# Order of the first loads, the diagonal of the decay, and two banks for the first batch's context tiles

### What is the reference?

```python
def attention(x):                       # x: (4, 256, 256), on layernorm(x); 32 heads of 8
    xx = shift_by_one_token(x) - x
    xk, xv, xr, xg = (x + xx * maa for maa in (maa_k, maa_v, maa_r, maa_g))
    r, k, v, g = xr @ Wr.T, xk @ Wk.T, xv @ Wv.T, silu(xg @ Wg.T)
    w, u = exp(-exp(time_decay)), faaaa
    # per head: weight of token j for token i: w**(i-j-1) if i > j, u if i == j, 0 otherwise
    y = chunked(r @ k * w_mat) @ v + r @ state * w**i
    return (group_norm(y) * gamma + beta) * g @ Wo.T

def context(query, kv):                 # kv: (4, 1601, 256), 16 heads of 16
    k, v = split(kv @ Wkv.T); k = where(k > 0, k + 1, exp(k))
    kv_sum, k_sum = sum_s(k_s * v_s), sum_s(k_s)
    return (q @ kv_sum / (q @ k_sum + 1e-6)) * sigmoid(query @ Wg.T + bg) @ Wo.T

x = x + attention(layernorm(x))
x = x + context(layernorm(x), ctx)
x = x + experts(layernorm(x))           # then four more blocks, which the change leaves alone
...
```

### Which lines change?

The first load of x brings batch 0 alone; the rest of x, `gamma`, `beta`, `sum_mask`, `bg_row` and the four weights of the back part go under a semaphore of their own, `late_in`, which is waited for later. The loads of the decay table are reordered. SyncE issues the second context and the first experts' weights only after TensorE's third projection. TensorE's first wait is for x and `ident` alone. The diagonal bonus becomes a product of GpSimd into the tile `att` and one wide addition on VectorE, which also takes over the multiplication by `strict`. ScalarE takes its two exponentials of the table earlier in its program, the first ahead of the copy of the transposed norm. Batch 0's odd context tiles go into `chain_bank`, and TensorE's waits on features move accordingly.

```diff
--- before.py
+++ after.py
@@ -111,7 +111,7 @@
         gate, a_sb, aT = sb("gate", [P, TOK, DIM]), sb("a_sb", [P, TOK, DIM]), sb("aT", [P, KT, SEQ])
         den = sb("den", [P, TOK * 16])
 
-        const_in, decay_in, x_in = sig("a_const_in"), sig("a_decay_in"), sig("x_in")
+        const_in, decay_in, x_in, late_in = sig("a_const_in"), sig("a_decay_in"), sig("x_in"), sig("a_late_in")
         weights_in, kv_weights_in, ctx_in = sig("a_weights_in"), sig("kv_weights_in"), [sig(f"ctx_in{n}", 16) for n in range(2)]
         zeroed, logw_ready, decay_arg, decay_exp, decay_strict, decay_ready = (sig("a_" + n) for n in (
             "zeroed", "logw_ready", "decay_arg", "decay_exp", "decay_strict", "decay_ready"))
@@ -144,25 +144,34 @@
         def x_of(i):
             return x_all[:, TOK * i:TOK * (i + 1), :]
 
-        decay_list = [(logw, d["time_decay"].partition_broadcast(P)), (delta, d["delta"]), (strict, d["strict"]), (diag, d["diag"]),
-                      (faaaa, d["faaaa"].partition_broadcast(P)), (logw_col, d["decay_col"]), (token_row, d["token_row"]),
-                      (token_left, d["token_left"])]
-        consts_list = [(maa[n], d["maa_" + n]) for n in "krvg"] + [(mask8, d["mask8"]), (blk8, d["blk8"]), (sum_mask, d["sum_mask"]), (bg_row, d["bg_row"]),
-                       (gamma, d["gamma"].partition_broadcast(P)), (beta, d["beta"].partition_broadcast(P))]
+        decay_list = [(logw, d["time_decay"].partition_broadcast(P)), (logw_col, d["decay_col"]), (delta, d["delta"]), (token_left, d["token_left"]),
+                      (token_row, d["token_row"]), (faaaa, d["faaaa"].partition_broadcast(P)), (diag, d["diag"]), (strict, d["strict"])]
+        consts_list = [(maa[n], d["maa_" + n]) for n in "krvg"] + [(mask8, d["mask8"]), (blk8, d["blk8"])]
+        late_list = [(gamma, d["gamma"].partition_broadcast(P)), (beta, d["beta"].partition_broadcast(P)), (sum_mask, d["sum_mask"]), (bg_row, d["bg_row"])]
+        LATE_WEIGHTS = ("WoT", "XWqT", "XWgT", "XWoT")
+        late_loads = len(late_list) + 1 + len(LATE_WEIGHTS)
+
+        def context_bank(i, p):
+
+            return chain_bank if i == 0 and p % 2 else ctx_bank
 
         with nc.Block() as block:
             @block.sync
             def _(sp):
-                sp.dma_start(x_all[:], d["x"].rearrange("b (j p) c -> p (b j) c", p=P)).then_inc(x_in.sem, 16)
+                sp.dma_start(x_of(0), d["x"][0].rearrange("(j p) c -> p j c", p=P)).then_inc(x_in.sem, 16)
                 sp.dma_start(ident[:], d["ident"]).then_inc(x_in.sem, 16)
                 for t, src in decay_list:
                     sp.dma_start(t[:], src).then_inc(decay_in.sem, 16)
                 for t, src in consts_list:
                     sp.dma_start(t[:], src).then_inc(const_in.sem, 16)
+                for t, src in late_list:
+                    sp.dma_start(t[:], src).then_inc(late_in.sem, 16)
+                sp.dma_start(x_all[:, TOK:, :], d["x"][1:].rearrange("b (j p) c -> p (b j) c", p=P)).then_inc(late_in.sem, 16)
 
                 def load_ctx(i):
                     sp.dma_start(ctxT[i % 2][:, :, :], d["ctxT"][i].rearrange("(k p) s -> p k s", p=P)).then_inc(ctx_in[i % 2].sem, 16)
 
+                sp.wait_ge(*proj_psum(0, 3))
                 load_ctx(1)
                 for n in range(2):
                     load_expert(sp, d, landing, expert_in, n)
@@ -204,10 +213,8 @@
                                        logw[:, heads].unsqueeze(2).to_broadcast([P, 16, P]), ALU.mult).then_inc(decay_arg.sem, 1)
                 for e in range(KT):
                     heads = slice(e * 16, (e + 1) * 16)
-                    pool.wait_ge(decay_exp.sem, e + 1)
-                    pool.tensor_tensor(decay[:, heads, :], decay[:, heads, :], strict[:].unsqueeze(1).to_broadcast([P, 16, P]),
-                                       ALU.mult).then_inc(decay_strict.sem, 1)
-                pool.wait_ge(const_in.sem, 16 * len(consts_list))
+                    pool.tensor_tensor(att[:, e, :, :], diag[:].unsqueeze(1).to_broadcast([P, 16, P]),
+                                       faaaa[:, heads].unsqueeze(2).to_broadcast([P, 16, P]), ALU.mult).then_inc(decay_arg.sem, 1)
                 pool.wait_ge(tables_ready.sem, 4)
                 for i in range(BATCH):
                     fold_gate(i)
@@ -220,13 +227,13 @@
             @block.scalar
             def _(act):
                 def load(name):
-                    act.dma_start(w[name][:], d[name].rearrange("(k p) n -> p k n", p=P)).then_inc(
-                        (kv_weights_in if name == "XWkvT" else weights_in).sem, 16)
+                    done = kv_weights_in if name == "XWkvT" else late_in if name in LATE_WEIGHTS else weights_in
+                    act.dma_start(w[name][:], d[name].rearrange("(k p) n -> p k n", p=P)).then_inc(done.sem, 16)
 
                 for name in ("WkT", "WrT", "WvT", "WgT", "XWkvT"):
                     load(name)
                 act.dma_start(ctxT[0][:, :, :], d["ctxT"][0].rearrange("(k p) s -> p k s", p=P)).then_inc(ctx_in[0].sem, 16)
-                for name in ("WoT", "XWqT", "XWgT", "XWoT"):
+                for name in LATE_WEIGHTS:
                     load(name)
                 steps = [0]
 
@@ -244,11 +251,11 @@
 
                     m, s = rows(p), p % 2
                     act.wait_ge(*ctx_psum(i, p + 1))
-                    step(act.activation(k_neg[0:m, s, :], ctx_bank[0:m, 0:DIM], ACT.Relu, scale=-1.0))
+                    step(act.activation(k_neg[0:m, s, :], context_bank(i, p)[0:m, 0:DIM], ACT.Relu, scale=-1.0))
                     n = i * CTILES + p - 2
                     if n >= 0:
                         act.wait_ge(kv_added.sem, n + 1)
-                    act.copy(v_ones[0:m, s, :, 0:P], ctx_bank[0:m, DIM:].rearrange("p (a b) -> p a b", a=KT)).then_inc(v_ones_ready.sem, 1)
+                    act.copy(v_ones[0:m, s, :, 0:P], context_bank(i, p)[0:m, DIM:].rearrange("p (a b) -> p a b", a=KT)).then_inc(v_ones_ready.sem, 1)
                     act.activation(k_exp[0:m, s, :], k_neg[0:m, s, :], ACT.Exp, scale=-1.0).then_inc(k_exp_ready.sem, 1)
 
                 def keep_projections(i):
@@ -326,10 +333,13 @@
                     act.wait_ge(decay_arg.sem, e + 1)
                     act.activation(decay[:, e * 16:(e + 1) * 16, :], decay[:, e * 16:(e + 1) * 16, :], ACT.Exp).then_inc(decay_exp.sem, 1)
 
+                decay_part(0)
                 for i in range(BATCH + 1):
                     j, front, back = i - 1, i < BATCH, i >= 1
                     if front:
                         transposed_norm(i)
+                    if i == 0:
+                        decay_part(1)
                     if back:
                         square(j)
                     if back and not front:
@@ -338,13 +348,9 @@
                     if front:
                         context(i, 0)
                         keep_projections(i)
-                    if i == 0:
-                        decay_part(0)
                     if front:
                         context(i, 1)
                         gate_tanh(i)
-                    if i == 0:
-                        decay_part(1)
                     if back:
                         keep_zT(j)
                     if back and not front:
@@ -411,6 +417,8 @@
 
                 def first_norm(i):
 
+                    if i == 1:
+                        dve.wait_ge(late_in.sem, 16 * late_loads)
                     norm_stats(x_of(i), 0).then_inc(first_stats.sem, 1)
                     dve.wait_ge(*first_stats(i, 1))
                     norm_sums(0)
@@ -432,7 +440,7 @@
                     dve.wait_ge(*k_exp_ready(i, p + 1))
                     if n >= 0:
                         dve.wait_ge(kv_added.sem, n + 1)
-                    dve.scalar_tensor_tensor(k_feat[0:m, s, :], ctx_bank[0:m, 0:DIM], 0.0, k_exp[0:m, s, :],
+                    dve.scalar_tensor_tensor(k_feat[0:m, s, :], context_bank(i, p)[0:m, 0:DIM], 0.0, k_exp[0:m, s, :],
                                              ALU.max, ALU.add).then_inc(k_feat_ready.sem, 1)
 
                 def shift_and_mix(i):
@@ -551,17 +559,21 @@
                 dve.wait_ge(zeroed.sem, 6)
                 first_norm(0)
                 dve.wait_ge(const_in.sem, 16 * len(consts_list))
-                dve.tensor_scalar(gamma[:], gamma[:], 0.5 * HD ** 0.5, None, ALU.mult).then_inc(tables_ready.sem, 1)
-                dve.tensor_scalar(beta[:], beta[:], 0.5, None, ALU.mult).then_inc(tables_ready.sem, 1)
-                dve.wait_ge(tables_ready.sem, 4)
+
+                def scale_gamma():
+
+                    dve.wait_ge(late_in.sem, 16 * late_loads)
+                    dve.tensor_scalar(gamma[:], gamma[:], 0.5 * HD ** 0.5, None, ALU.mult).then_inc(tables_ready.sem, 1)
+                    dve.tensor_scalar(beta[:], beta[:], 0.5, None, ALU.mult).then_inc(tables_ready.sem, 1)
 
                 def decay_part(e):
 
+                    heads = decay[:, e * 16:(e + 1) * 16, :]
```

(42 more changed lines are left out.)

### Where does the old version spend its time?

One profiled execution on the slowest core, in us unless ns is written; L12 is line 12 of the kernel. 1 busy time (PEld: TensorE's weight loads), 2 busy tenths in 40 slices (PEclk: granted clock), 3 DMA queues, 4 the chain that ended last, 5 costly groups with the idle time before them and its releaser, 6 DMA issues.

```text
span 1392.9 us, 20408 instructions
## 1 busy us (share of the span) xinstructions
PE 1158.8 (83%) x7136; PEld 748.5 (54%) x7136; DVE 817.0 (59%) x1724; ACT 593.2 (43%) x1123; POOL 267.3 (19%) x245
## 2 busy tenths in 40 slices
PE   3789898876989999995748779887998879988886
PEld 2355555543868888884423435353555436543355
DVE  2745545434567777775438746775665756666622
ACT  2232423222365555552412456544643546445630
POOL 3300000002445555532500022001300013000000
PEclk9899999975999999997867999999899999998998
DMA  9010100002111111101261233322232133223000
GB/s 311 2 48 1 48 1 1 1 0 69 46 46 46 46 46 46 39 27 62 71 104 51 36 87 85 89 37 54 83 55 82 37 65 87 43 82 51 15 8 8
DMA packets 63787, 73.71 MB, mean 53 GB/s; under 512 B 12265, under 2 KB 50346, under 8 KB 63682
## 3 DMA queue, kind: packets, MB, share of 16 engines
q1 hardware_dynamic: 60962, 68.09, 19.1%
q10 hardware_dynamic: 2720, 4.26, 0.9%
HBM read 59.69 MB, written 12.46 MB: 52 GB/s over the span
## 4 chain that ended last, share of the span: by engine, by line
PE 20%; DVE 12%; issue 12%; DMA 3%; SPq 3%; ACT 1%; POOL 1%; DVEq 0%; POOLq 0%; ACTq 0%
DVE chunk_max L1960 7%; PE c_bank L2234 3%; PE c_bank L2220 3%; PE c_bank L2045 3%; PE c_bank L2196 3%; PE c_bank L2128 2%; PE c_bank L2140 2%; PE c_bank L2178 1%; SPq L1563 1%; DMA q_stack<-max_row 1%; DMA q_parts<-q_part 1%; DVE c_den L1987 1%; PE c_bank L2151 1%; SPq L1580 1%; DMA c_ctxT<-in_ctxT 1%
## 5 line engine op out<-in xcount | busy, mean ns | idle before, releaser
L1790 ACT ACTIVATE probs<-c_bank 128x512 f32<-128x512 f32 x384 | 224.3, 599 | 298.4 <-PE c_bank L2220 295.5
L1960 DVE TENSOR_REDUCE chunk_max<-c_bank 128x1 f32<-128x512 f32 (+1 forms) x512 | 264.2, 567 | 148.3 <-PE c_bank L2196 146.6
L2196 PE MATMUL c_bank<-k_stack,q_stack 96*128 96x512 bf16 (+1 forms) x512 | 173.7, 366 | 43.4 <-DVE chunk_max L1960 23.0
L2220 PE MATMUL c_bank<-q_stack,k_stack 99*128 99x256 bf16 (+1 forms) x832 | 161.1, 285 | 33.3 <-DMA q_stack<-max_row 21.8
L2220 PEld LDWEIGHTS c_bank<-q_stack,k_stack 99*128 99x128 bf16 (+1 forms) x832 | 74.3, 102 | 122.0 <-issue 39.5
L2234 PE MATMUL c_bank<-probs,c_v 128*32 128x256 f32 (+1 forms) x1664 | 119.8, 404 | 3.2 <-ACT c_den L1779 1.8
L2196 PEld LDWEIGHTS c_bank<-k_stack,q_stack 96*128 96x128 bf16 x512 | 52.1, 103 | 116.0 <-DVE chunk_max L1960 76.2
L998 PE MATMUL b_bank<-lnT_hi,w_hi 128*128 128x512 f32 x256 | 105.0, 410 | 7.4 <-DVE h_full L1232 6.7
L999 PE MATMUL b_bank<-lnT_lo,w_hi 128*128 128x512 f32 x256 | 102.8, 402 | 0.0
L1000 PE MATMUL b_bank<-lnT_hi,w_lo 128*128 128x512 f32 x256 | 102.7, 401 | 0.0
L1049 POOL TENSOR_TENSOR h_lo<-h_full,h_hi 128x512 fp32r<-128x512 f32 x64 | 85.8, 1341 | 68.3 <-ACT h_hi L1096 68.3
(11 more groups left out here) (277 smaller groups left out, 2159.8 us busy)
## 6 DMA issues: line engine op xcount, KB each, us to landing
k_stack<-k_parts SPq DMA_DIRECT2D x96, 128.0 KB, 4.3
k_parts<-k_part SPq DMA_DIRECT2D x24, 384.0 KB, 3.0
c_ctxT<-in_ctxT SPq DMA_DIRECT2D x5, 1601.0 KB, 6.8
k_stack<-k_parts SPq DMA_DIRECT2D x96, 72.1 KB, 2.6
landing<-in_gateT SPq DMA_DIRECT2D x8, 512.0 KB, 3.8
landing<-in_upT SPq DMA_DIRECT2D x8, 512.0 KB, 4.7
landing<-in_downT SPq DMA_DIRECT2D x8, 512.0 KB, 5.7
a_ctxT<-in_ctxT SPq DMA_DIRECT2D x2, 1601.0 KB, 9.8
```

What stands on the lines that cost most here:

```text
L1790: act.activation(probs[:, (g * PAIRS + b) % 2, t % 4].rearrange("p t s -> p (t s)"), score_bank(g, t)[:], ACT.Exp).then_inc(prob_ready.sem, 1)
L1960: dve.tensor_reduce(chunk_max[:, u % (2 * GROUP), c:c + 1], bank[MAX_BANKS[n % 3]][:, 0:width(c)], AX.X, ALU.max).then_inc(max_read.sem, 1)
L2196: pe.matmul(bank[MAX_BANKS[n % 3]][:, 0:width(c)], q_stack[0:STACK, g * GROUP + h, j * P:(j + 1) * P], k_stack[0:STACK, g % 2, h, c * CHUN ...
L2220: last = pe.matmul(score_bank(g, t)[0:m, e * SEQ:(e + 1) * SEQ], k_stack[0:DEEP, g % 2, h, tile * P:tile * P + m], q_stack[0:DEEP, g * GRO ...
```

### How fast was the old version?

| what | value |
| --- | --- |
| time, median of 3 runs | 1400.48 us (1400.17 to 1401.3) |
| the profiled execution: its own time | 1394.74 us |
| the profiled execution: its span | 1392.9 us |
| TensorE (PE) busy | 1158.8 us, 83% |
| VectorE (DVE) busy | 817.0 us, 59% |
| ScalarE (ACT) busy | 593.2 us, 43% |
| GpSimd (POOL) busy | 267.3 us, 19% |
| PE busy, 0 to 24 us | 0.04 us |
| PE busy, 24 to 42 us | 17.39 us |
| PE busy, 42 to 54.5 us | 3.10 us |
| PE busy, 54.5 to 74 us | 19.37 us |
| PE busy, 74 to 93 us | 12.61 us |
| PE busy, 93 to 150 us | 53.14 us |

### What did the forecast say?

TensorE was taken to wait three times in the first batch for something other than its own work. Loads 3.5, diagonal 10 and banks 5 us sum to 18.5 us: 1382 us, range 1376 to 1390.

### Faster or slower?

Run time went down by 0.73%.

| | before | changed |
| --- | --- | --- |
| median of 4 runs | 1400.33 us (1397.53 to 1401.3) | 1387.34 us (1386.73 to 1391.26) |
| ratio of the times | | 0.9927, 95% interval 0.9904 to 0.9951 |
| span of the profiled execution | 1392.9 us | 1389.5 us |
| decay constants there (first `logw` exponential) | 17.75 us | 16.06 us |
| first projection starts | 28.02 us | 32.37 us |

The kernel is faster, by 13.0 us by the medians and by 0.73%, about 10.2 us, by the ratio. `kv_sums`, made at the end of a batch's context tiles, marks the end of the first batch: it comes 9.1 us earlier, and batches 1 and 2 keep 9.0 to 9.1 us of it.

The account below looks back on a forecast made before the run.

Parts of the forecast that it names:

- the second term of the sum: First batch, diagonal of the decay: wide operations replace 16 small VectorE operations and TensorE's wait goes; gain 10 us.
- a wait of 9 us: First block: attention products start at 51.75 us, scores ready at about 42.7; wide operations behind the mixes remove these 9 us.
- its way to a slower end: First batch: GpSimd and VectorE slow each other, early features and norm wait, TensorE stays at low clock; near 1404 us, slower 0.02.
- The loads: Start of the first batch: three quarters of x out of the way, so constants land earlier and TensorE starts sooner; gain 3.5 us.
- the landing of the decay constants: Start of the first batch: decay constants expected at about 13 us, where the decay tables started at 17.75 before.
- The chain behind it: Half of GpSimd's 7.17 us product, ScalarE's exponential of about 2 us, copy of the transposed norm; ends near 20 us, not 25.75.
- The loss to TensorE's low clock: First projections: TensorE has rested and runs the first ones at half speed, which returns about 2 us of the loads' gain.
- The second half of the decay: First batch: this half costs as much as before, but the context tile at 54.6 us takes 1.95 us instead of 3.75.
- The banks: First batch, tiles 8 to 12: two banks let one tile's features be made under the next product; five steps give 5 us.
- its five steps: Tiles 8 to 12 of the first batch: a step needs about 2.5 us instead of 3.70; together 5 us.
- what is won here reaches the end: First batch: the stages behind start when it ends, so its gain should reach the kernel's end.

### Why was the prediction wrong in its size?

I had forecast 1382 us (1376 to 1390) from 1400.48, a gain of 18.5 us; measured were 1387.34 from 1400.33, a gain of 13.0 by medians, and by the ratio of 0.9927 (0.9904 to 0.9951) one of 10.2, which from 1400.48 would be 1390.3 us. So the direction was right and the size too large. That the median lies inside the range is partly luck: the terms of the sum all lie in the first batch, which gained 9.1 us, and 1400.48 less 9.1 is 1391.4. The step that failed is the second term of the sum: 10 us for the diagonal of the decay. With that part alone undone the end of the first batch moved from 84.0 to 84.6 us, in a run whose decay constants landed 0.87 us earlier, so it is worth 0.6 to 1.5 us in the changed kernel.

**The main cause.** The new work on GpSimd holds up VectorE's mixes, which TensorE waits for. The forecast said that the wide operations lie behind the mixes, where VectorE has slack, so that a wait of 9 us between the scores and the first attention product `att` goes. It goes (0.1 us is left), but GpSimd's diagonal products run from 24.15 to 31.95 us, over the first mixes. The two `mix_k` operations, with both tensor inputs in SBUF, took 7.46 us instead of 0.88, and the first projection started at 32.37 us instead of 28.02. With the products left out (a memset in their place) `mix_k` took 0.88 us, the projection started at 25.89 us and the first batch ended 6.6 us earlier, at 77.4 us. With the products cut into eight pieces a mix waited for one piece only and the batch ended at 80.8 us. With the same products begun behind the mixes it ended at 81.2 us. Those runs rule out the loads and TensorE's clock as the reason, since in all three the constants landed within 0.3 us of the changed kernel's and the first projection took the same 3.75 us.

This is what the Trainium skill says in "SBUF — State Buffer", section "Who interferes with whom": a VectorE instruction with two SBUF inputs contends with a GpSimd instruction that reads SBUF, and the one that comes first keeps the shared ports for its whole length. The trace agrees, with 3.71 and 3.82 us for operations of 0.47 us. Operations with one input in PSUM kept their 0.42 and 0.69 us beside GpSimd. The forecast had this only as one link of its way to a slower end, with no price of its own, and left it out of the sum, although the trace of the kernel before had a sign of it: 16 small operations took 9.70 us from 42.01 us on, begun beside GpSimd's multiplication by `strict`, and 4.28 us alone:

```profile
36.59 9.02 POOL L208 TENSOR_TENSOR decay<-decay,strict 128x2048 f32<-128x2048 f32 x2 [10.72 <-ACT decay L327]
...
54.35 4.28 DVE L562 SCALAR_TENSOR_TENSOR decay<-diag,faaaa,decay 128x128 f32<-128x128 f32 x16
```

One of the small operations at 42 us took 3.76 us; the median of all 32 is 0.34.

**The loads, forecast 3.5 us.** With the loads alone undone the first batch ended at 86.4 us, so they are worth 2.4. The step that missed is the landing of the decay constants, forecast at 13 us and seen at 16.06 (17.75 before; 15.19 to 16.35 in the other traces with these loads). The chain behind it was told rightly: half of GpSimd's product, the exponential, the copy of the norm, which ended at 23.13 us instead of near 20. The loss to TensorE's low clock was forecast at 2 us; from the start of the first to the start of the third projection it is 6.08 us against 3.53, so 2.5 us more.

**The second half of the decay, part of the same 10 us.** About 2 us were to come from a context product at full clock. (The two parts, 9 and 1.8 us, were carried as 10.) That product did run at full clock, in 1.98 us for 3.75, but the distance from the first to the second `att` stayed at 8.2 us, because VectorE sets it: `att`, `k_feat`, two wide operations of 2.28 and 2.29 us and `k_feat` again fill it but for a pause of 0.60 us. The forecast let this half cost as much as before. With the diagonal made by the 16 small operations again (4.28 us against 4.57 for the two wide ones) there was no such pause and the distance was 7.26 us, about 1 us less.

**The banks, forecast 5 us.** The mechanism was right and the size a little small. The tiles start 2.18 us apart instead of 3.70, where the forecast had 2.5, and its five steps of 1.2 us would have been 6 us and not 5. With one bank again the first batch ended 4.8 us later, in a run that was ahead by 1.4 us at the first `att`; from there to the end of the batch it took 40.7 us instead of 34.4, so the banks are worth about 6.3 us.

**The sum.** Undone one at a time, the parts are worth 2.4, 0.6 to 1.5 and about 6.3 us, 9.3 to 10.2 us together, where the first batch gained 9.1. They need not add up exactly: earlier loads move GpSimd's products, too, and each number comes from one trace. Batches 1 and 2 kept 9.0 to 9.1 us. That what is won here reaches the end was right, but not to the microsecond. In the two profiled executions batch 3 gained 4.2 us more, where the granted clock was 0.90 and 1.00 against 0.66 and 0.69, and the stage behind lost: the experts (the block behind this stage) began 14.8 us earlier, while the spans differ by 3.4 us only. The kernel before alone had medians of 1400.33 us in 4 runs and 1395.48 in 25 others. How much of the 13.0 us of the medians beyond the 9.1 is the change's own stays open, since no run here controls the clock.

### What carries over to other kernels?

Before work is moved to GpSimd, list what VectorE does in the same stretch: each of its operations with two SBUF inputs can wait for a whole GpSimd instruction, so what counts is how long one such instruction is and who waits for the operation behind it. Here 7.8 us of "free" work on an idle engine cost the critical path 6.6 us. If it can't be moved out of the way, shorter pieces make the wait shorter (7.46 to 2.32 us for the first two mixes), though GpSimd then took 9.74 us for the same work. Where a stage ends in a steady pace of one engine behind another, look at a second bank: here it took 1.5 us off each of the last tiles.

### What did the runs show of the hardware?

VectorE and GpSimd took turns instruction by instruction: with eight pieces queued on GpSimd and eight mixes on VectorE, each mix took 1.15 to 1.25 us and both queues went on together, rather than GpSimd's whole queue going first. A scaling with a single input in SBUF was held up as well: with the diagonal made the old way `beta`'s, 0.28 us alone, took 4.58 us beside GpSimd's multiplication by `strict`, while operations that read one input from PSUM and one from SBUF were not (0.42 and 0.69 us). And TensorE's first work after a rest ran at its low clock for the first projection (3.75 us) and part of the second (2.48 to 3.14 us for 1.89), wherever the first projection stood (24.59 to 34.37 us). With only the second bank taken away these were 3.53 and 1.89 us. Two traces record the granted clock there: it was 0.50 from 24 to 32 us with one bank, while TensorE rested but for 0.07 us, and 0.50 in the same stretch with the products in eight pieces.
